# Expert rows added into one table of residual rows by the indirect DMA, in place of two tables summed on VectorE

## What was changed

There is one table `sum` of N + 1280 rows. During the image stage the residual rows of each image are stored from `T` into it. The scatters of the experts add onto its rows (`compute_op=ALU.add`) and no longer carry a bounds check; empty slots point to the 1280 spare rows behind the table. GpSimd waits before each expert until all scatters of the expert before have landed. At the end `sum` is loaded back into `T`, each image under its own semaphore, and TensorE turns it back directly.

```diff
-        zero = sb("zero", [P, PIX])
+        zero = sb("zero", [P, ET, P])
...
-        pair_d = nc.dram_tensor("pair", [KTOP * N, P], F32)
+        sum_d = nc.dram_tensor("sum", [N + CAP, P], F32)
...
# SyncE
-            for k in range(KTOP):
-                for b in range(B):
-                    sp.dma_start(pair_v[k, :, b * TI:(b + 1) * TI, :], zero[:].rearrange("p (t c) -> p t c", c=P)
-                                 ).then_inc(s["cleared"], 16)
+            sp.dma_start(spare_v, zero[:]).then_inc(s["spare_cleared"], 16)
+
+            def store_rows(b):
+                used(sp, "t3_added", b + 1)
+                sp.dma_start(sum_v[:, bass.ds(b * TI, TI), :], T[:, bass.ds(b * TI, TI), :]
+                             ).then_inc(s["t_stored"], 16)
+
             with sp.Fori(3, B) as b:
                 load_image(b)
+                store_rows(b - 3)
+            for b in range(B - 3, B):
+                store_rows(b)
...
-            def last_pass(i):
-                for ahead in range(AHEAD):
-                    used(sp, "o_ready", AHEAD * (i - 1) + ahead + 1)
-                    for k in range(KTOP):
-                        sp.dma_start(yl[ahead][k], pair_v[k, :, bass.ds((AHEAD * i + ahead) * TI, TI), :]
-                                     ).then_inc(s[f"yl_loaded{ahead}"], 16)
...
-            first_apart(sp, B // AHEAD, last_pass)
+            for b in range(B):
+                sp.dma_start(T[:, b * TI:(b + 1) * TI, :], sum_v[:, b * TI:(b + 1) * TI, :]
+                             ).then_inc(s[f"t_loaded{b}"], 16)
...
# GpSimd
-            pool.memset(empty[:, :, DESTC], NOWHERE).then_inc(s["emptied"], 1)
+            pool.iota(empty[:, :, DESTC], pattern=[[1, ET]], base=N, channel_multiplier=ET, **exact
+                      ).then_inc(s["emptied"], 1)
...
-            pool.wait_ge(s["cleared"], 16 * KTOP * B)
+            pool.wait_ge(s["spare_cleared"], 16)
+            pool.wait_ge(s["t_stored"], 16 * B)
 
             def send(i):
                 for par in range(2):
+                    if par == 0:
+                        used(pool, "y_sent1", 16 * ET * i)
+                    else:
+                        wait_alone(pool, "y_sent0", 16 * ET * (i + 1))
                     for c, (t0, t1) in enumerate(CHUNKS):
                         wait_alone(pool, "y_ready", len(CHUNKS) * (2 * i + par) + c + 1)
                         for t in range(t0, t1):
                             pool.indirect_dma_start(
-                                out=pair_d.ap(), out_offset=bass.IndirectOffsetOnAxis(ap=dest[par][:, t:t + 1], axis=0),
-                                in_=yo[par][:, t, :], in_offset=None, bounds_check=KTOP * N - 1, oob_is_err=False,
+                                out=sum_d.ap(), out_offset=bass.IndirectOffsetOnAxis(ap=dest[par][:, t:t + 1], axis=0),
+                                in_=yo[par][:, t, :], in_offset=None, compute_op=ALU.add,
                             ).then_inc(s[f"y_sent{par}"], 16)
...
# TensorE
-                    wait_alone(pe, "o_ready", b + 1)
-                    used(pe, "oT_saved", WR * (b - 1))
-                    for h in range(2):
-                        turn([fa, fb][par][h], lambda t: o_sb[par][:, h * HT + t, :], "o_turned")
+            for b in range(B):
+                bank = [fa, fb][b % 2]
+                pe.wait_ge(s[f"t_loaded{b}"], 16)
+                used(pe, "oT_saved", WR * (b - 1))
+                for h in range(2):
+                    turn(bank[h], lambda t: T[:, b * TI + h * HT + t, :], "o_turned")
...
# VectorE
-                    link(dve.tensor_scalar(second[:], col(I1C), mine, float(N), ALU.not_equal, ALU.mult))
...
-                    dve.tensor_tensor(dest[par][:], second[:], col(DESTC), ALU.add).then_inc(s["dest_ready"], 1)
+                    dve.tensor_copy(dest[par][:], col(DESTC)).then_inc(s["dest_ready"], 1)
...
-                    link(dve.tensor_tensor(o_sb[par][:], T[:, bass.ds(b * TI, TI), :], yl[ahead][0], ALU.add))
-                    dve.tensor_tensor(o_sb[par][:], o_sb[par][:], yl[ahead][1], ALU.add).then_inc(s["o_ready"], 1)
```

More of the change, by code:

```diff
@@ L78 @@
 DEPTH = max(ahead for _, _, ahead in STEPS)
-IMAGE_LINKS, EXPERT_LINKS, SUM_LINKS = 49, 5, 1
+IMAGE_LINKS, EXPERT_LINKS = 49, 5
 def image_loop(eng, walk, begin_round=None, end_round=None):
@@ L285, in bass_metaformer @@
         wsl = [sb(f"wsl{i}", [P, ET]) for i in range(2)]
-        second = sb("second", [P, ET])
         dest = [sb(f"dest{i}", [P, ET], U32) for i in range(2)]
         yo = [sb(f"yo{i}", [P, ET, P]) for i in range(2)]
[L290 to L293, removed]
         oT = [xin, xfT]
         slots_d = nc.dram_tensor("slots", [E * CAP, ROW], F32)
-        pair_d = nc.dram_tensor("pair", [KTOP * N, P], F32)
+        sum_d = nc.dram_tensor("sum", [N + CAP, P], F32)
         slots_v = slots_d.ap().rearrange("(e p t) r -> e p t r", e=E, t=ET)
-        pair_v = pair_d.ap().rearrange("(k p g) c -> k p g c", k=KTOP, g=TILES)
+        sum_v = sum_d.ap()[0:N, :].rearrange("(p g) c -> p g c", g=TILES)
+        spare_v = sum_d.ap()[N:N + CAP, :].rearrange("(p g) c -> p g c", g=ET)
         s = {}
@@ L307, in names @@
                 s[n] = sem(n)
-        names("weights_in small_in blocks_zeroed weights_split zeroed emptied cleared slots_empty ident_ready "
+        for b in range(B):
+            names(f"t_loaded{b}")
+        names("weights_in small_in blocks_zeroed weights_split zeroed emptied slots_empty ident_ready "
               "pool_consts pool_chain fold_ps folded key_ps keys x_loaded x_windowed x_turned x_saved var_f "
@@ L316, in bass_metaformer @@
               "cnt_ready pos_done slots_ready scattered g_loaded0 g_loaded1 we_loaded0 we_loaded1 g_turned "
-              "gT_saved m1_done gelu_done m2_done y_ready dest_ready y_sent0 y_sent1 yl_loaded0 yl_loaded1 "
-              "yl_loaded2 yl_loaded3 o_ready o_turned oT_saved stored0 stored1 vec_chain stood")
+              "gT_saved m1_done gelu_done m2_done y_ready dest_ready y_sent0 y_sent1 t_stored spare_cleared "
+              "o_turned oT_saved stored0 stored1 vec_chain stood")
         def used(eng, name, value):
@@ L668, in save @@
             def save(i):
-                for ahead in range(AHEAD):
-                    b, par = AHEAD * i + ahead, ahead % 2
-                    used(act, f"stored{par}", 16 * (AHEAD // 2 * i + ahead // 2))
+                for par in range(2):
+                    b = 2 * i + par
+                    used(act, f"stored{par}", 16 * i)
                     for r in range(WR):
@@ L680, in save @@
                                   ).then_inc(s[f"stored{par}"], 16)
-            first_apart(act, B // AHEAD, save)
+            first_apart(act, B // 2, save)
         @block.tensor
@@ L888, in _ @@
             second_product(E // 2 - 1, QS - 1)
-            def turn_back(i):
-                for ahead in range(AHEAD):
-                    b, par = AHEAD * i + ahead, ahead % 2
-                    wait_alone(pe, "o_ready", b + 1)
-                    used(pe, "oT_saved", WR * (b - 1))
-                    for h in range(2):
-                        turn([fa, fb][par][h], lambda t: o_sb[par][:, h * HT + t, :], "o_turned")
-            first_apart(pe, B // AHEAD, turn_back)
+            for b in range(B):
+                bank = [fa, fb][b % 2]
[3 more added lines that the diff above has]
+                    turn(bank[h], lambda t: T[:, b * TI + h * HT + t, :], "o_turned")
         @block.vector
@@ L1158, in save_rows @@
                     dve.scalar_tensor_tensor(wa[:], col(I1C), mine, col(W1C), ALU.is_equal, ALU.mult)
-                    dve.scalar_tensor_tensor(wb[:], col(I1C), mine, col(W2C), ALU.not_equal, ALU.mult)
-                    link(dve.tensor_scalar(second[:], col(I1C), mine, float(N), ALU.not_equal, ALU.mult))
+                    link(dve.scalar_tensor_tensor(wb[:], col(I1C), mine, col(W2C), ALU.not_equal, ALU.mult))
                     link(dve.tensor_tensor(wsl[par][:], wa[:], wb[:], ALU.add))
-                    dve.tensor_tensor(dest[par][:], second[:], col(DESTC), ALU.add).then_inc(s["dest_ready"], 1)
+                    dve.tensor_copy(dest[par][:], col(DESTC)).then_inc(s["dest_ready"], 1)
                     wait_alone(dve, "dest_ready", 2 * i + par + 1)
@@ L1199, in _ @@
             weigh(E // 2 - 1, QS - 1)
[L1202 to L1210, removed]
-                    link(dve.tensor_tensor(o_sb[par][:], T[:, bass.ds(b * TI, TI), :], yl[ahead][0], ALU.add))
-                    dve.tensor_tensor(o_sb[par][:], o_sb[par][:], yl[ahead][1], ALU.add).then_inc(s["o_ready"], 1)
-                assert chain[0] == AHEAD * SUM_LINKS, chain
-            first_apart(dve, B // AHEAD, sums)
 def kernel(**inputs):
```

## The program it belongs to

```python
def _L1_ffn_ref(x, gate_w, w1, b1, w2, b2):     # E, K, F = 8, 2, 512; N = 8192 tokens
    C = math.ceil(CAP_FACTOR * N / E)           # 1280 rows for each expert
    ...
    keep = pos < C
    buf = jnp.zeros((E, C + 1, Dx), x.dtype).at[flat_e, pos_safe].set(xf[token_ids])
    h = jax.nn.gelu(jnp.einsum('ecd,edf->ecf', buf[:, :C], w1) + b1[:, None, :], approximate=False)
    expert_out = jnp.einsum('ecf,efd->ecd', h, w2) + b2[:, None, :]
    gathered = expert_out[flat_e, jnp.minimum(pos_safe, C - 1)]
    w = (topk_vals.reshape(N * K) * keep).astype(x.dtype)
    out = (gathered * w[:, None]).reshape(N, K, Dx).sum(axis=1)
    ...
t = t + _L1_ffn_ref(_ln_t(t), ...)
```

## The kernel as it stood

| | before |
|---|---|
| three runs, us | 665.07, 669.51, 672.85 |
| span of the profiled execution, us | 662.3 |
| TensorE matmul, busy share of the span | 68% |
| VectorE / ScalarE / GpSimd, busy share | 50% / 46% / 42% |
| moved by DMA | 52.18 MB, mean 79 GB/s |

### Profiler output for the unedited kernel

How to read it: one execution, slowest core, us unless ns; L and a number is a source line. 1 busy time by engine, 2 the same in 40 slices (tenths; PEclk the granted TensorE clock), 3 DMA queues, 4 the chain that set the end, 5 groups by cost and what they waited for, 6 DMA issues and landing times. The chain is left out here.

```text
span 662.3 us, 9726 instructions
## 1 busy us (share of the span) xinstructions
PE 451.6 (68%) x2612; PEld 351.0 (53%) x2612; DVE 332.7 (50%) x1350; ACT 303.1 (46%) x754; POOL 279.0 (42%) x308
## 2 busy tenths in 40 slices
PE   2628678795886857959955650300999999999153
PEld 2514656664665556647642450200677788787142
DVE  3252758876886866776847444020223332322174
ACT  3436576856748737648563230200434334334023
POOL 6020212375383571762734717245055554454500
PEclk9868687687775876966766565555899999999665
DMA  2089500011020130100000000001133223321397
GB/s 85 2 313 411 208 1 32 2 54 44 19 79 0 37 124 0 45 20 7 31 5 6 7 1 10 2 1 64 59 113 101 81 77 101 108 68 33 107 396 293
DMA packets 23577, 52.18 MB, mean 79 GB/s; under 512 B 6481, under 2 KB 11683, under 8 KB 23544
## 3 DMA queue, kind: packets, MB, share of 16 engines
q1 hardware_dynamic: 15736, 36.91, 15.5%
q0 software_dynamic: 6656, 10.69, 4.9%
q10 hardware_dynamic: 1152, 4.19, 1.6%
HBM read 23.11 MB, written 31.88 MB: 83 GB/s over the span
## 5 line engine op out<-in xcount | busy, mean ns | idle before, releaser
L458 POOL DMA_INDIRECT slots<-xr,slot x128 | 131.5, 1027 | 139.4 <-DVE slot L1123 92.4
L529 POOL DMA_INDIRECT pair<-yo,dest x80 | 78.2, 978 | 86.6 <-DVE yo L1174 44.5
L663 ACT ACTIVATE he<-fb,b1c 128x512 f32<-128x512 f32 (+1 forms) x48 | 29.1, 616 | 78.2 <-PE fb L859 78.2
L711 PE MATMUL gx<-ident,xr 128*128 128x128 f32 x64 | 16.7, 412 | 65.6 <-ACT xr L557 59.4
L711 PE MATMUL fa<-ident,xn 128*128 128x128 f32 x96 | 23.4, 400 | 45.6 <-ACT xn L557 22.4
L557 ACT ACTIVATE xr<-T,dsh,drs 128x128 f32<-128x128 f32 (+1 forms) x64 | 25.5, 480 | 53.9 <-POOL dsh L451 48.0
L614 ACT ACTIVATE h<-md 82x512 f32<-82x512 f32 x64 | 36.1, 588 | 26.5 <-PE md L783 26.3
L711 PEld LDWEIGHTS gx<-ident,xr 128*128 128x128 f32 x64 | 10.9, 207 | 70.1 <-ACT xr L557 34.3
L788 PEld LDWEIGHTS md<-w3n,h 82*128 82x128 f32 x256 | 39.8, 248 | 13.2 <-ACT h L614 13.2
L788 PE MATMUL md<-w3n,h 82*128 82x2 f32 x256 | 40.5, 293 | 5.5 <-ACT h L614 5.5
L711 PEld LDWEIGHTS fa<-ident,xn 128*128 128x128 f32 x96 | 16.1, 202 | 51.1 <-ACT xn L557 23.1
(11 more groups left out here) (217 smaller groups left out, 1013.8 us busy)
## 6 DMA issues: line engine op xcount, KB each, us to landing
pair<-zero SPq DMA_DIRECT2D x16, 512.0 KB, 9.8
slots<-empty SPq DMA_DIRECT2D x8, 660.0 KB, 8.3
g<-slots SPq DMA_DIRECT2D x8, 660.0 KB, 5.3
xin<-in_x SPq DMA_DIRECT2D x8, 512.0 KB, 3.4
w<-in_w SPq DMA_DIRECT2D x16, 256.0 KB, 3.1
slots<-xr,slot POOLq DMA_INDIRECT x128
out<-xin ACTq DMA_DIRECT2D x4, 512.0 KB, 5.1
out<-xfT ACTq DMA_DIRECT2D x4, 512.0 KB, 4.4
```

Source lines behind the costliest of these rows:

```text
L458: pool.indirect_dma_start(out=slots_d.ap(), out_offset=bass.IndirectOffsetOnAxis(ap=slot[:, k, j:j + 1], axis=0), in_=xr[:, j, :], in_offs ...
L529: pool.indirect_dma_start(out=pair_d.ap(), out_offset=bass.IndirectOffsetOnAxis(ap=dest[par][:, t:t + 1], axis=0), in_=yo[par][:, t, :], i ...
L663: act.activation(he[q % 2][:, f, 0:n], first_ps[f][:, 0:n], ACT.Gelu, bias=b1c[:, bass.ds((2 * i + par) * FC + f, 1)]).then_inc(s["gelu_do ...
L711: last = pe.transpose(bank[:, t * P:(t + 1) * P], src(t), ident[:])
```

## On the chip

Change in run time: +1.8%.

The kernel after takes 678.68 us (median of four runs, 677.66 to 680.20) against 667.29 us before: a ratio of 1.0182, with a 95% interval of 1.0123 to 1.0242. It is slower, by 1.2% to 2.4%. The profiled execution of after has a span of 676.6 us and a time of 678.67 us, so 2.1 us lie outside the span.

A forecast was written before the change was run, and what follows sets the result against it. The prediction took the last 38 us, a DMA-bound tail, to bound the kernel where the change acts most. From 669.5 us it took 10 off the tail and added 2 for the last landing: 661.5 us, range 653 to 677.

The forecast's parts named there:

- the wait between experts is free: Between experts on GpSimd: 5.6 us idle and 1.27 us a scatter let a landing of some 5 us fit at no cost.
- The rival that it named: Expert stage: accumulating scatters of 2.5 us make GpSimd take 28 us an expert, about 735 us; slower by over 1% had 0.20.
- 10 us off the last pass: Tail of 38 us after the scatters: half the table loads and both adds go, saving 10 us.
- the earlier first store: Start of the last pass: first output issued about 4 us earlier, without a pair of loads and 2.5 us of adds.
- the sum by bytes: Last pass: 8.4 MB instead of 12.6 MB at the same 331 GB/s gives 25 us instead of 38.
- 2 us for the last landing: End of the expert scatters: only the last accumulating landing lies on the path, and it costs 2 us more.
- the residual stores and the dropped zero fill: Image stage, DMA mostly idle: 4.2 MB of stores added and 8.4 MB of fill dropped, counted as nothing.
- the one wrong term: Expert stage on GpSimd: an accumulating scatter still issues in 1.27 us, so the wait for landings costs nothing.

## Looking back

### Why the prediction was wrong

The prediction was 661.5 us, in a range of 653 to 677 us, from 669.5 us before; measured were 678.68 us, against 667.29 us before.

The main cause of the loss: an accumulating scatter of 128 rows keeps GpSimd 1.54 us where a plain one kept it 0.97 us, and the new wait between experts adds 2.6 to 3.3 us of idle time to it. Ten scatters and the wait make 21.2 us an expert, TensorE needs 18.6 us, and so the pace of the eight experts passes from TensorE to GpSimd: 168.0 us from the first scatter to the last landing instead of 144.5 us.

Neither part costs this alone. With the accumulate replaced by a plain write, which overwrites the residual rows, and the wait kept, the stage took 144.1 us and the kernel 655.92 us. With the accumulate kept, and every second expert sent to a second table, which is not read at the end, so that no expert waits for the one just before it, the stage took 151.1 us and the kernel 662.01 us. Over the 144.1 us of plain writes both together cost 23.9 us: 7.0 us for the dearer scatters, and another 16.9 us for a wait that costs nothing beside plain ones.

Point by point:

- The prediction said that the wait between experts is free, because GpSimd idles 5.6 us between experts, issues a scatter in 1.27 us and a landing of up to some 5 us fits in. This is the step that failed. It took the 1.27 us from the plain scatter and kept it for the accumulating one, and so looked for the price of the accumulate only in the landing. The landing was well within its bound (3.3 us). But a scatter's period became 1.85 us. TensorE's 18.6 us an expert leave 5.9 us over ten plain scatters of 1.27 us; the dearer scatters take 5.8 us of them (10 x 0.58 us), and nothing is left for the landing. (The two scatters from which the prediction took the 18.6 us lie 18.5 us apart; 18.6 us is the mean over seven experts.)
- The rival that it named, dearer scatters that make GpSimd bound the experts, is what happened; its size was off. It supposed 2.5 us and 28 us an expert, 735 us in all; 1.85 us and 21.2 us were measured. The prediction gave a time more than 1% slower a chance of 0.20.
- It forecast 10 us off the last pass, since half the table loads and both adds go. The stretch behind the last landing became 7.8 us shorter, of which 4.1 us are the earlier first store, as forecast (about 4 us). The stores brought the other 3.7 us, where the forecast left about 6: the stretch moved fewer bytes, but at 283 GB/s and not at the 331 GB/s that the sum by bytes kept, and the first store beside the loads still took 7.4 us.
- It added 2 us for the last landing; its landing took 1.1 us more (3.29 us instead of 2.24).
- It counted nothing for the residual stores and the dropped zero fill in the image stage. The first expert scatter started 1.3 us earlier (478.8 us instead of 480.1), but with plain writes and the same image stage it started at 480.35 us, so no gain is shown there.

How the one wrong term carries the whole result: with scatters at 1.85 us and the wait an expert takes over 2.5 us more than TensorE needs (21.2 against 18.6), 17.8 us over seven experts, and the last expert takes 5.7 us more from its first scatter to the last landing (19.9 us instead of 14.2). That is 23.5 us lost, against 7.8 us won in the last pass and 1.3 us by which the first scatter started earlier.

Two places of the Trainium skill bear on this. Its page "Perfetto Trace Analysis", section "DMA Instruction — SWDGE (GPSIMD)", says that the profiler ends such an instruction when GpSimd has written the last descriptor, not when data have moved; the trace agrees, as 1.54 us stayed 1.54 us with half the bytes, and the landing came at 3.1 us. Its page "DMA: Bandwidth & Descriptors", section "Rules for kernel authors", says that an accumulate reads its destination and writes it later, and that another write in between is lost, so that the earlier DMA's semaphore is to be waited for; this is why the change needs the wait at all, and no run here adds to one table without it.

### What to carry to other kernels

When an operation changes its kind, do not carry over its duration from the old rows: here the same 128 rows of the same bytes cost GpSimd 0.97 us as a write and 1.54 us as an accumulate. Compare an engine that is off the critical path with the one on it by its whole period (issue, plus any new wait), and ask how much the slack still holds if each term grows: dearer scatters and a wait that each fitted into the same 5.9 us of slack an expert did not fit into it together. And when a change pairs a saving at the end with a price for each turn of a loop, multiply the price out over the turns before trusting the saving.

### What the runs showed of the hardware that was not expected

An accumulating indirect scatter of 128 rows took GpSimd 1.54 us against 0.96 to 0.97 us for a plain one, whether its rows had 512 or 256 bytes, with 112 more packets each, and landed at 3.3 us (3.1 us with half rows) against 2.2 us. Leaving out the bounds check changed nothing that shows: a plain scatter took 0.97 us with it and 0.96 us without.
